# Two halves of a small fp32 product written to two column groups of the PE array

### Which function is being tuned?

```python
def rgat_conv(x, W, q, k, b, src, dst, etype, heads, out_ch, n_nodes):
    xr = jnp.einsum('nd,rdf->rnf', x, W)          # W: 3 relations x 768 x 768
    oi = xr[etype, dst]
    oj = xr[etype, src]
    qi = oi @ q                                   # q, k: 768 x 4 heads
    kj = oj @ k
    alpha = jax.nn.leaky_relu(qi + kj, NEG_SLOPE)
    ...                                           # softmax over the edges of a target, weighted sum of oj

h = jnp.maximum(_layernorm(x), 0.0)
x = x + _L0_gnn_ref(h, edge_index, L0_gnn_W, L0_gnn_b)
h = jnp.maximum(_layernorm(x), 0.0)
x = x + _L1_gnn_ref(h, ...)                       # rgat_conv with W1, q1, k1, then elu, then rgat_conv with W2, q2, k2
```

### What does the change do?

Each half of the product goes to its own 32-column group of the array: the first half to PSUM partitions 0 to 7 of bank 4 as before, the second to partitions 64 to 71 of bank 5. ScalarE then copies the result to SBUF in two instructions of 8x384 in place of one of 8x768, and TensorE waits for both.

```diff
 FOLDS = (2, 1, 0)
 NF = 2 * KT
+WQ_AT = (0, 64)
...
             def keep_folded(r):
                 act.wait_ge(wt_used, KT * (r + 1))
-                nc.scalar.activation(wqT.rearrange("p (a c) -> p a c", a=2), ps[0:2 * HEADS[1], 4:6, 0:HALF], ACT.Copy).then_inc(wqT_in, 1)
+                for h in range(2):
+                    nc.scalar.activation(wqT[:, h * HALF:(h + 1) * HALF], ps[WQ_AT[h]:WQ_AT[h] + 2 * HEADS[1], 4 + h, 0:HALF], ACT.Copy).then_inc(wqT_in, 1)
...
             def fold(r):
                 w = 2 * HEADS[1]
-                pe.wait_ge(wqT_in, r + 1)
+                pe.wait_ge(wqT_in, 2 * (r + 1))
...
             def wq_tile(q):
...
                 for h in range(2):
-                    last = mm(ps[0:2 * HEADS[1], 4 + h, 0:HALF], qk1[:, f, :, :].rearrange("p a h -> p (a h)"), wt[q % 2][:, h * HALF:(h + 1) * HALF], start=(f == 0), stop=(f == KT - 1))
+                    last = mm(ps[WQ_AT[h]:WQ_AT[h] + 2 * HEADS[1], 4 + h, 0:HALF], qk1[:, f, :, :].rearrange("p a h -> p (a h)"), wt[q % 2][:, h * HALF:(h + 1) * HALF], start=(f == 0), stop=(f == KT - 1))
                 last.then_inc(wt_used, 1)
```

### What did one profiled run look like?

The page is one execution under the profiler, slowest core; times in us unless marked ns, Lnnn a source line. Parts: engine busy times, 40 slices in busy tenths (PEclk is TensorE's granted clock), DMA queues, the critical chain, the costliest instruction groups (busy, mean ns, idle before and its releaser), DMA issues.

```text
span 1756.8 us, 24768 instructions
## 1 busy us (share of the span) xinstructions
PE 1503.4 (86%) x6326; PEld 879.5 (50%) x6330; DVE 928.3 (53%) x2169; ACT 220.5 (13%) x530; POOL 1032.8 (59%) x1112
## 2 busy tenths in 40 slices
PE   5889989899856998878889899954997999898986
PEld 2445545455534555545544455533554655454543
DVE  8575722343433888996777787702533345222233
ACT  1555200000000111000100023320110011000000
POOL 1598266665443778884077776514656662666664
PEclk9989999999965999878999999965998999999998
DMA  8201588888620131101188877730232111888888
GB/s 300 100 19 48 173 272 258 272 291 273 227 66 4 54 109 38 37 20 37 58 268 262 265 248 252 208 100 1 56 84 54 47 46 46 270 263 273 261 262 265
DMA packets 86808, 271.76 MB, mean 155 GB/s; under 512 B 32156, under 2 KB 32531, under 8 KB 86743
## 3 DMA queue, kind: packets, MB, share of 16 engines
q0 software_dynamic: 51072, 199.44, 37.5%
q1 hardware_dynamic: 34807, 65.62, 10.5%
q10 hardware_dynamic: 864, 5.90, 0.9%
HBM read 239.28 MB, written 31.62 MB: 154 GB/s over the span
## 4 chain that ended last, share of the span: by engine, by line
PE 65%; issue 11%; POOL 9%; DMA 7%; DVE 4%; another core or an unknown queue 1%; ACT 1%; DVEq 0%; POOLq 0%; SPq 0%; PEldq 0%; ACTq 0%
PE ps L1271 13%; PE ps L1310 13%; PE ps L1244 10%; POOL ring L506 7%; PE ps L1312 6%; PE ps L1313 6%; PE ps L1142 5%; DMA ring<-keys,idxr 4%; PE ps L1188 3%; PE ps L1185 2%; PE ps L1205 2%; PE ps L1092 2%; PE ps L1063 1%; DMA ring<-rows,idxr 1%
## 5 line engine op out<-in xcount | busy, mean ns | idle before, releaser
L1271 PE MATMUL ps<-wreg,hT 128*128 128x384 f32 x1440 | 490.5, 503 | 8.2 <-PEq L1264 6.6
L506 POOL DMA_INDIRECT ring<-keys,idxr x312 | 330.7, 1060 | 190.3 <-issue 82.8
L475 POOL DMA_INDIRECT ring<-rows,idxr x304 | 312.8, 1029 | 218.1 <-PEq L1299 76.5
L1271 PEld LDWEIGHTS ps<-wreg,hT 128*128 128x128 f32 x1440 | 282.7, 197 | 204.9 <-issue 27.8
L1310 PE MATMUL ps<-ring,zw 128*128 x664 | 227.5, 496 | 25.8 <-DVE zw L1040 19.2
L1244 PE MATMUL ps<-ring,zw 128*128 x664 | 224.6, 495 | 24.7 <-DVE zw L869 19.5
L975 DVE TENSOR_TENSOR hn<-hn,al 128x1024 f32 (+1 forms) x166 | 137.2, 827 | 166.4 <-POOL al L524 108.3
L475 POOL DMA_INDIRECT ring<-rows,idx x152 | 148.1, 975 | 116.2 <-PE ps L1244 58.9
L1310 PEld LDWEIGHTS ps<-ring,zw 128*128 128x128 f32 x664 | 122.8, 191 | 124.9 <-issue 52.8
L1244 PEld LDWEIGHTS ps<-ring,zw 128*128 128x128 f32 x664 | 125.3, 192 | 118.5 <-issue 40.7
L1038 DVE TENSOR_TENSOR ring<-ring,al x166 | 159.3, 960 | 35.3 <-SPq L393 19.6
(11 more groups left out here) (185 smaller groups left out, 1246.8 us busy)
## 6 DMA issues: line engine op xcount, KB each, us to landing
wreg<-in_L_gnn_W SPq DMA_DIRECT2D x11, 2304.0 KB, 9.1
rows<-stage SPq DMA_DIRECT2D x30, 386.0 KB
rows<-stage SPq DMA_DIRECT2D x30, 384.5 KB
stT<-targets_row ACTq DMA_DIRECT2D x6, 960.0 KB
ring<-keys,idxr POOLq DMA_INDIRECT x312
ring<-rows,idxr POOLq DMA_INDIRECT x304
rows<-stT SPq DMA_DIRECT2D x10, 384.0 KB, 3.0
xs<-in_x SPq DMA_DIRECT2D x3, 1152.0 KB, 13.1
```

Of the source, the lines that this page charges most:

```text
L475: nc.gpsimd.indirect_dma_start(ring[:, t % (2 * RING), 0:WIDTH[l]], None, rows[l], bass.IndirectOffsetOnAxis(idx[:, t:t + 1], 0)).then_inc ...
L506: nc.gpsimd.indirect_dma_start(kb[:, n % KSEMS, t % KB, 0:4], None, keys[l], bass.IndirectOffsetOnAxis(idxr[:, t:t + 1], 0)).then_inc(k_in ...
L1271: last = mm(ps[:, 2 * (nt % 2) + h, 0:HALF], hT[:, k, nt * P:(nt + 1) * P], wreg[:, r % 2, k, h * HALF:(h + 1) * HALF], start=(k == 0), st ...
```

### How long did it take before?

| | |
|---|---|
| time, median of 3 runs | 1641.3 us (1640.31 to 1646.14) |
| span of the profiled execution | 1756.8 us, 24768 instructions |
| mean granted TensorE clock of that execution | 0.921 |
| TensorE matmul busy | 1503.4 us (86%), x6326 |
| TensorE weight load busy | 879.5 us (50%) |
| VectorE / ScalarE / GpSimd busy | 928.3 / 220.5 / 1032.8 us |
| DMA | 271.76 MB, mean 155 GB/s |
| chain that ended last, by engine | PE 65%, issue 11%, POOL 9%, DMA 7%, DVE 4% |
| share of that chain of line 1092, the products of the fold | PE ps L1092 2% |
| share of line 1063, transposes of weights and nodes | PE ps L1063 1% |

### What did the forecast say?

The prediction took TensorE to bound the kernel where the change acts. From 1641.3 us it subtracted 4.2 us for twelve pairs and added 0.3 us for the split eviction: 1637.4 us, range 1632 to 1643.

### What happened to the run time?

About level: a run takes 0.46% less time than it did.

With the halves in two column groups the kernel took 1633.31 us (median of 7 runs, 1627.37 to 1637.21) against 1640.99 us before (7 runs, 1634.77 to 1646.14). The ratio is 0.9954, with a 95% interval of [0.9933, 0.9975]: 7.5 us less, between 4.1 and 11.0.

The account below looks back on a forecast made before the run.

Parts of the forecast that it names:

- the eviction: ScalarE's copy of 768 columns, 0.80 us, becomes two instructions: an estimated 0.15 us more in each of the first two folds.
- what bounds the kernel there: First two folds: TensorE alternates products (1.46 us) and six transposes (0.87 us) without gap; what follows moves up with it.
- the overlap inside a pair: Four matmul instructions of a pair: only second and third share time, 1.04 us in place of 1.39, saving 0.35 us.
- The term of the twelve pairs: First two folds: twelve pairs save 0.35 us each, 4.2 us in all.
- the case that the prediction held for less likely: All four instructions of a pair pair off: 12 x 0.69 = 8.3 us, 1633 us; faster by over 0.5% got 0.11.
- the last fold: Third fold's six pairs: 2.1 us saved, all lost while VectorE waits for the first gathered rows.
- a cost of changing groups: No overlap; matrix load (0.09 us) and like drain exposed, two changes a pair, 18 pairs: 6 us, 1648 us; slower got 0.06.

### Why the prediction held its range but sized the gain at half

**Main cause.** The kernel became 7.5 us faster (4.1 to 11.0) because the two halves of each small product, written to partitions 0 to 7 and 64 to 71, run side by side. A pair takes 0.75 us of TensorE's time instead of 1.39. Twelve of the eighteen pairs stand ahead of the first layer's projection, where TensorE sets the pace: 12 x 0.64 = 7.7 us, of which 5.75 us are left in the trace when the projection starts. With the groups in these twelve alone the kernel took 1632.99 us against 1639.59, 5.4 us less by the ratio (2.3 to 8.5). With the groups in the last six alone it took 1639.13 us, no gain (0.7 us less to 4.3 us more). With only ScalarE's copy of the result (the eviction) split in two it took 1641.34 us, no gain either. With each pair issued four times in the first two folds, column groups made 26.6 us of difference (1682.05 against 1655.42 us), and the projection started 27.3 us earlier.

**Right: what bounds the kernel there.** The prediction said that in the first two folds TensorE alternates between transposes and products with no gap, and that what follows moves up with it. The projection started 5.75 us earlier with the change, and in the repeated form 27.3 us earlier with 26.6 us less in the end.

**Wrong: the overlap inside a pair.** This is the step that failed. The prediction took the four matmul instructions of a pair (two for each float32 product) to start in program order, so that only the second and the third could share time: 1.04 us a pair, 0.35 us saved. The trace shows starts at 0, 7, 326 and 333 ns, so all four share time, two and two: 0.75 us a pair, 0.64 us saved. The term of the twelve pairs was 4.2 us and is 7.7 us. The forecast of 1637.4 us meant a net gain of 3.9 us, which lies just under the interval of the measured one. The measured 1633.31 us is near the case that the prediction held for less likely, with all four instructions in pairs, 1633 us. That the number is met so closely is partly luck, as that sum (12 x 0.69 = 8.3 us) had nothing for the losses below. What the order does was measured by itself: eight products of a block took 2.75 us with the halves in turn, 4.05 us with four of one half and then four of the other, and 5.33 us on the same columns. In the middle case the sixteen instructions filled twelve slots of 0.32 us, which they can only if the second group runs ahead of three instructions that precede it in the program.

The Trainium skill, "TensorE: Matmul & The Clock Gate", section "Why this matters for your kernels", tells to put small outputs at 32-partition steps so that the matmuls run together, with starts within 4 ns of each other. The trace agrees in kind: the halves start 7 ns apart, not 4, and a pair runs 1.39 / 0.75 = 1.85 times as fast. The same page of the Trainium skill, section "Step-by-step: what each phase is for", says that matmuls stay in program order and only weight loads are pulled ahead. By that rule the second group could start only beside the last instruction of the first, and the sixteen would need fifteen slots; they took twelve (4.05 us), so here the measurement decides.

**Missed: the register loads.** They are not in the sum at all. Between the first two folds TensorE's sequencer loads ten registers, 6.7 us that are partly hidden behind products already issued. The idle time went from 4.18 to 5.45 us, so 1.3 us of the 7.7 were lost again. In the kernels with each pair issued four times the same gap was 1.50 us with products of 5.33 us a block and 4.14 us with products of 2.75 us.

**Half right: the last fold.** The prediction put the saving of the third fold at 2.1 us and lost all of it in the wait for the first gathered rows, which the next stage sums. The fold's products really ended 3.4 us sooner (11.5 to 8.1 us), and TensorE then waited 2.21 us for VectorE and the gather. But the trace before had an unusually slow first gather, 4.15 us against 1.42 to 2.05 us elsewhere. In an ordinary execution of the ungrouped fold TensorE itself came last, by about 1.2 us (212.25 against 211.06 us, in the trace with the groups in the first two folds only). So something can pass: with the fold ungrouped the sums began 14.3 us after the last write of rows, set by TensorE, and with it grouped 12.8 to 14.3 us after, set by the gather, which is 0 to 1.5 us less. At the end they can't be seen: the run with the last fold alone showed no gain. Whether they are used up in the gathers that follow or only lost in the scatter of the runs is open.

**Right in size: the eviction.** The prediction gave 0.15 us to each of two folds, an estimate for which it named no row, for two 8x384 copies in place of one 8x768. They took 0.48 us each against 0.80 us. From the end of the products to the transposes that need them it was 0.89 us in the trace before and 1.08 us after, 0.2 us more.

**Not seen: a cost of changing groups.** The prediction's way to a slower kernel, 1648 us, was an exposed weight load and drain at each change of group. In alternating order a slot lasts 0.32 us, as it did on the same columns, so none is seen.

**The sum again.** The first fold, from its first product to its last, took 11.72 us before (20.83 to 32.55) and 8.65 us after (20.73 to 29.38), 3.1 us less. The gap at the register loads took 1.3 us more. From the next transposes to the projection it was 20.50 us before (36.73 to 57.23) and 16.64 us after (34.84 to 51.48), 3.9 us less. With a start 0.1 us earlier, these make the 5.75 us. Told by cause it is 7.7 us for twelve pairs, less 1.3 us at the register loads, less 0.4 us for two evictions, less 0.3 us for TensorE's new wait for ScalarE's copy between the last two pairs: 5.7 us. With at most 1.5 us from the last fold (0.7 us by the interval of the run with that fold alone) it makes 5.7 to 7.2 us, inside the measured interval.

**How far a trace can be trusted.** One pair of traces gives this sum only to about a microsecond. With the groups in the first two folds the projection started at 51.48 and at 52.84 us in two kernels whose code is the same up to there, and without them at 56.84, 57.23 and 58.11 us in three. The projection stage itself, from its start to its end, takes 141.2 to 141.5 us in three traces and 144.4 to 145.5 us in the five others, with the change (141.2) as without it in that stretch (141.4 in the run with the groups in the last fold alone). What differs is the granted clock: over that stage it was 0.93 in the three short ones and 0.90 or 0.91 in the five long ones, and the stage's length times that clock is nearly the same, about 131 us (141.2 x 0.93, 144.6 x 0.91). Rows of two traces show it (columns: the stretch in us and its length, busy us of PE, PEld, DVE, ACT and POOL, the granted clock, the DMA share, GB/s), first the kernel before, then the one with the groups in the last fold alone:

```profile
60.00:200.00 140.00, 127.05 (x597) 74.80 (x597) 98.86 (x368) 67.32 (x182) 103.89 (x153) 0.90 0.14 46
```

```profile
60.00:200.00 140.00, 127.28 (x615) 74.75 (x613) 102.40 (x372) 68.52 (x186) 103.73 (x153) 0.93 0.13 46
```

Nothing of the change is in that stretch, yet in equal time TensorE got through 597 and 615 matmuls. The timed runs show the same. Of 29 runs of the kernel before, the six with a granted clock of 0.930 or 0.931 took 1642.0 us on average, the six with 0.934 or 0.935 took 1634.5 us. The clock is no rival for the gain, though: in the seven runs with the change it was 0.928 to 0.933, no higher than the 0.930 to 0.935 of these 29.

### What carries over to other kernels?

Where a product has few output rows and comes in two halves, put the halves at different 32-partition steps and issue them in turn: here that nearly halved the time of a pair for one extra eviction. Multiply the saving by the pairs that stand where TensorE alone sets the pace, and subtract what shorter work no longer hides: register loads on the sequencer, another engine's copies, and transfers that were only just in time. When the expected effect is near the scatter of the runs, repeat the changed operation in both forms; four times the work turned an uncertain 7 us into a clear 27 us.

### What did the runs show of the hardware that was not expected?

- A float32 matmul stands as two instructions, and those of two products in different column groups interleave: starts at 0, 7, 326 and 333 ns, though in the program one product stands before the other.
- The groups need not keep the program's order, but the reach is short: with eight instructions of one group ahead of eight of the other, four overlapped (4.05 us against 2.75 in alternation and 5.33 on the same columns).
- Ten register loads on TensorE's sequencer take 6.7 us, and how much of it is seen depends on the products issued ahead: 5.45, 4.18, 4.14, 2.78 and 1.50 us idle with products that last 0.75, 1.39, 2.75, 4.05 and 5.33 us a block.
- On a single core an execution's time moves by several microseconds with the granted clock: the same projection stage took 141.2 to 141.5 us at 0.93 and 144.4 to 145.5 us at 0.90 or 0.91.
